# First attention: when the copies of queries and keys are made and moved, by which engine, and when the turned probabilities are read

## The edit

TensorE makes one stack of copies in each of steps 6, 7, 0 and 1 (`copy_out`) in place of two in steps 6 and 7. ScalarE moves the first stack out of PSUM in step 6, VectorE the others at the ends of its steps 7, 0 and 1; before, each engine moved two. ScalarE's copy of turned probabilities moves from behind the exponentials of a step to the head of the next step. `weigh` lags five steps, the tile of turned probabilities has four buffers in place of two, and the copy of the finished output and its projection come one step later.

```diff
-                PT = tb("a_probsT", [P, 2, 4, TPB, P])
+                PT = tb("a_probsT", [P, 4, 4, TPB, P])
...
 # ScalarE
-                        def spread(i, u, s):
-                            e.wait_ge(S["x_psum"], i * 4 + s + 1)
+                        def spread(i, u):
+                            e.wait_ge(S["x_psum"], i * 4 + 1)
                             past(e, S["s_psum"], (i - 1) * NQ)
-                            e.activation(QKX[:, u, s, :, :].rearrange("p a t -> p (a t)"), ps[:, XBANK + 1, :], ACT.Copy).then_inc(S["x_odd"], 1)
+                            e.activation(QKX[:, u, 0, :, :].rearrange("p a t -> p (a t)"), ps[:, XBANK, :], ACT.Copy).then_inc(S["x_even"], 1)
...
                         def step(n, before, cur, ahead):
+                            lagged(evac, 4, n, before, cur)
                             if ahead is not None:
                                 prepare(*ahead, n)
                             if cur is not None:
                                 exps(*cur, n)
-                            lagged(evac, 3, n, before, cur)
-                            if ahead is not None and n in (6, 7):
-                                spread(*ahead, 2 * (n - 6) + 1)
+                            if ahead is not None and n == 6:
+                                spread(*ahead)
...
 # VectorE
-                            if n in (6, 7):
-                                s = 2 * (n - 6)
-                                e.wait_ge(S["x_psum"], i * 4 + s + 1)
-                                past(e, S["s_psum"], (i - 1) * NQ)
-                                e.tensor_copy(QKX[:, u, s, :, :].rearrange("p a t -> p (a t)"), ps[:, XBANK, :]).then_inc(S["x_even"], 1)
+
+                        def spread(i, u, s):
+                            e.wait_ge(S["x_psum"], i * 4 + s + 1)
+                            past(e, S["s_psum"], (i - 1) * NQ)
+                            e.tensor_copy(QKX[:, u, s, :, :].rearrange("p a t -> p (a t)"), ps[:, XBANK + s % 2, :])\
+                             .then_inc(S["x_odd"] if s % 2 else S["x_even"], 1)
...
-                            past(e, S["pv_done"], i * NQ + q - 1)
+                            past(e, S["pv_done"], i * NQ + q - 3)
...
                         def finish(i, u, n):
-                            if n == 4:
+                            if n == 5:
...
                                 prepare(*ahead, n)
+                            if ahead is not None and n == 7:
+                                spread(*ahead, 1)
+                            if cur is not None and n in (0, 1):
+                                spread(*cur, n + 2)
...
 # TensorE
                             if n in (6, 7):
-                                for s in (2 * (n - 6), 2 * (n - 6) + 1):
...
+                                copy_out(i, n - 6)
+
+                        def copy_out(i, s):
+                            if s == 0:
+                                e.wait_ge(S["low_ready"], i + 1)
+                                e.wait_ge(S["rot_k"], i + 1)
+                            elif s == 1:
+                                e.wait_ge(S["vm_ready"], i * 4 + 4)
+                            else:
+                                e.wait_ge(S["x_odd"] if s % 2 else S["x_even"], i * 2 + 1)
+                            for x in range(2):
+                                for m, part in enumerate((QKh, QKl)):
+                                    ins = e.matmul(ps[:, XBANK + s % 2, x * SEQ:(x + 1) * SEQ], copies[:, s, 2 * x + m, :], part[:, x, :],
+                                                   start=(m == 0), stop=(m == 1))
+                            ins.then_inc(S["x_psum"], 1)
...
                         def finish(i, u, n):
-                            if n == 5:
+                            if n == 6:
...
                         def step(n, before, cur, ahead):
                             if cur is not None:
                                 scores(*cur, n)
+                                if n in (0, 1):
+                                    copy_out(cur[0], n + 2)
...
                             lagged(turn, 3, n, before, cur)
-                            lagged(weigh, 4, n, before, cur)
+                            lagged(weigh, 5, n, before, cur)
```

More of the change, by code:

```diff
@@ L487, in evac @@
                             e.wait_ge(S["pT_psum"], 2 * (i * NQ + q) + 2)
-                            past(e, S["pv_done"], i * NQ + q - 1)
-                            e.activation(PT[:, q % 2, 2:4, :, :].rearrange("p a b c -> p (a b c)"), ps[:, TBANK + 1, :], ACT.Copy).then_inc(S["pT_odd"], 1)
+                            past(e, S["pv_done"], i * NQ + q - 3)
+                            e.activation(PT[:, q % 4, 2:4, :, :].rearrange("p a b c -> p (a b c)"), ps[:, TBANK + 1, :], ACT.Copy).then_inc(S["pT_odd"], 1)
                         def finish(i, u, n):
@@ L547, in evac @@
                             e.wait_ge(S["pT_psum"], 2 * (i * NQ + q) + 1)
-                            past(e, S["pv_done"], i * NQ + q - 1)
-                            e.tensor_copy(PT[:, q % 2, 0:2, :, :].rearrange("p a b c -> p (a b c)"), ps[:, TBANK, :]).then_inc(S["pT_even"], 1)
+                            past(e, S["pv_done"], i * NQ + q - 3)
+                            e.tensor_copy(PT[:, q % 4, 0:2, :, :].rearrange("p a b c -> p (a b c)"), ps[:, TBANK, :]).then_inc(S["pT_even"], 1)
                         def finish(i, u, n):
-                            if n == 4:
+                            if n == 5:
                                 e.wait_ge(S["pv_done"], (i + 1) * NQ)
@@ L645, in weigh @@
                                     ins = e.matmul(ps[32 * j:32 * j + 32, OBANK + u, qt * P:(qt + 1) * P], VM[:, u, kb, j, 2 * rp + gp, :],
-                                                   PT[:, q % 2, j, kb, :], start=(q == 0 and kb == 0),
+                                                   PT[:, q % 4, j, kb, :], start=(q == 0 and kb == 0),
                                                    stop=(q == NQ - 1 and kb == TPB - 1), skip_group_check=True)
```

## What the kernel has to compute

```python
q, k, v = (heads(x @ W.T) for W in (Wq, Wk, Wv))      # 16 heads, dk = 8
q, k = _rope(q, sin, cos), _rope(k, sin, cos)
scores = jnp.einsum('bhqd,bhkd->bhqk', q, k) / jnp.sqrt(jnp.float32(dk))
scores = scores + slopes[None, :, None, None] * rel[None, None]   # -|distance| times a slope per head
attn = jax.nn.softmax(scores, axis=-1)
out = jnp.einsum('bhqk,bhkd->bhqd', attn, v)
return merge(out) @ Wo.T
```

## The kernel as it stood

| what | value |
|---|---|
| profiled execution | 2115.32 us, its span 2113.5 us |
| TensorE matmul busy | 1636.0 us (77%) |
| VectorE busy | 1675.7 us (79%) |
| ScalarE busy | 1396.8 us (66%) |
| GpSimd busy | 1149.4 us (54%) |
| 250 to 300 us, inside the first attention | TensorE 42.33, VectorE 38.65, ScalarE 42.93, GpSimd 28.94 us of 50 |

### Its profile

How to read it: one execution, slowest core, us unless ns; L and a number is a source line. 1 busy time by engine, 2 the same in 40 slices (tenths; PEclk the granted TensorE clock), 3 DMA queues, 4 the chain that set the end, 5 groups by cost and what they waited for, 6 DMA issues and landing times. The chain is left out here.

```text
span 2113.5 us, 44750 instructions
## 1 busy us (share of the span) xinstructions
PE 1636.0 (77%) x11768; PEld 1217.4 (58%) x11768; DVE 1675.7 (79%) x4420; ACT 1396.8 (66%) x4344; POOL 1149.4 (54%) x1560
## 2 busy tenths in 40 slices
PE   3888888881899999796999998866666666666476
PEld 2666666660566666583666666664455455555365
DVE  4887777775899998545999996656699999999744
ACT  2988788884687777634777876546755555555545
POOL 1665565661577767104776764000189899999500
PEclk9999999995899999997999999988888888889788
DMA  5000000000000000000000000000233444334001
GB/s 157 18 2 2 2 2 2 1 2 0 1 1 0 0 0 1 1 0 0 2 0 0 0 0 2 1 0 4 86 139 142 152 144 153 145 139 159 20 12 40
DMA packets 28876, 80.90 MB, mean 38 GB/s; under 512 B 6868, under 2 KB 19264, under 8 KB 20416
## 3 DMA queue, kind: packets, MB, share of 16 engines
q1 hardware_dynamic: 28736, 79.44, 10.6%
HBM read 76.81 MB, written 2.62 MB: 38 GB/s over the span
## 5 line engine op out<-in xcount | busy, mean ns | idle before, releaser
L1571 PE MATMUL ps<-Y,ident 128*128 128x256 f32 x1024 | 293.0, 445 | 164.8 <-POOL Y L1455 98.9
L1571 PEld LDWEIGHTS ps<-Y,ident 128*128 128x128 f32 x1024 | 222.7, 225 | 231.4 <-POOL Y L1455 111.8
L760 POOL TENSOR_SCALAR w_probs<-w_probs,w_sum 128x192 f32<-128x192 f32 (+1 forms) x512 | 244.5, 496 | 190.8 <-DVE w_sum L894 190.6
L1497 ACT ACTIVATE ps<-m_dt,m_A 128x255 f32 (+1 forms) x512 | 213.3, 462 | 202.0 <-DVE ps L1528 134.3
L442 POOL TENSOR_SCALAR a_probs<-a_probs,a_sum 128x256 f32<-128x256 f32 x512 | 243.3, 495 | 168.2 <-DVE a_sum L544 168.0
L1449 POOL TENSOR_TENSOR Y<-m_bcb,m_du 128x1024 f32<-128x1024 f32 x128 | 301.1, 2369 | 31.2 <-PE ps L1571 30.5
L811 ACT ACTIVATE w_probs<-w_scores,w_min 128x192 f32<-128x192 f32 (+1 forms) x512 | 212.2, 417 | 100.5 <-DVE w_min L888 99.5
L483 ACT ACTIVATE a_probs<-a_scores,a_min 128x256 f32<-128x256 f32 x512 | 253.6, 501 | 19.2 <-DVE a_min L538 19.2
L538 DVE CUSTOM_DVE_ANT_0 a_scores<-ps,a_dist 128x256 f32<-128x256 f32 x512 | 186.5, 420 | 58.2 <-PE ps L622 32.5
L750 POOL TENSOR_TENSOR w_rs<-w_qk,w_xpos 128x256 f32<-128x256 f32 x256 | 207.3, 840 | 33.0 <-DVE w_qk L864 30.6
L1528 DVE TENSOR_TENSOR_SCAN ps<-ps,Y 128x1024 f32<-128x1024 f32 x96 | 219.7, 2289 | 3.1
(11 more groups left out here) (181 smaller groups left out, 3848.8 us busy)
## 6 DMA issues: line engine op xcount, KB each, us to landing
m_bcb<-m_bc_rows SPq DMA_DIRECT2D x64, 1024.0 KB, 4.6
X<-in_x SPq DMA_DIRECT2D x4, 512.0 KB, 6.6
out_x<-X SPq DMA_DIRECT2D x8, 256.0 KB, 2.3
w_qkv<-in_wqkv SPq DMA_DIRECT2D x2, 768.0 KB, 4.5
a_copies_in<-in_copies SPq DMA_DIRECT2D x1, 1024.0 KB, 7.2
g_w<-in_w SPq DMA_DIRECT2D x2, 341.0 KB
a_rope<-in_rope SPq DMA_DIRECT2D x1, 512.0 KB, 3.8
w_wo<-in_wo SPq DMA_DIRECT2D x2, 256.0 KB, 4.9
```

The lines of the kernel that those rows point to most:

```text
L760: e.tensor_scalar(pr, pr, SM[:, m, s, j:j + 1], 1.0, ALU.mult, ALU.mult).then_inc(S["n_ready"], 1)
L1497: e.activation(decay(k)[:, n * SEQ + 1:(n + 1) * SEQ], DT[:, ch, bass.ds(i, 1), 1:SEQ].rearrange("p a s -> p (a s)"), ACT.Exp, scale=A[:, ...
L1571: ins = e.matmul(ps[:, ABANK + m, ch * SEQ:(ch + 1) * SEQ], ident[:, :], HB[:, k % NH, n, :], start=(k == 0 and n == 0), stop=(k == NPC - ...
```

## On the chip

The kernel now needs 0.66% more time.

The changed kernel takes 2133.0 us (median of 5 runs, 2129.76 to 2134.37), the kernel before 2117.73 us (median of 5, 2113.43 to 2124.55). The ratio is 1.0066, with a 95% interval from 1.0043 to 1.0088: slower by two thirds of a per cent. The profiled execution has a span of 2131.2 us against 2113.5 us.

A forecast was written before the change was run, and what follows sets the result against it. No engine is full in the first attention; waits between engines in step lose the time. 1.03 us of waits removed, against 0.68 us more on VectorE and a new wait, net 0.5 us over 16 sequences, 8 us: 2110 us, between 2099 and 2121.

The forecast's parts named there:

- costs a buffer and nothing else: First attention: reading the probabilities one step later was to cost one buffer and no time.
- that last wait: VectorE's wait for the scores of step 7, 0.68 us in the timeline before, expected to go.
- a new wait in step 0: The scores of step 0 now follow VectorE's last move of a stack; named as a cost, without a size.
- 0.68 us more on VectorE: VectorE takes one more stack move of 0.678 us, part of it in its idle time.
- the 1.03 us won: TensorE's waits in steps 6 and 7: 0.53 us before the fourth stack, 0.50 us before the output projection, each sequence.
- The feared way to the other side: VectorE bounds steps 7 to 3, adding 0.68 us and most of a scores latency per sequence: about 2127 us; slower 0.15.
- TensorE's wait for ScalarE before the fourth stack: 0.53 us a sequence until ScalarE has moved the second stack; the change was to take it away.
- its wait before the output projection: TensorE's 0.50 us a sequence until the operand is copied; to be laid beside the wait for the remainder.
- the chain that prepares the next sequence: ScalarE's idle wait for its sum, then rounding, remainder and first copies, 272.71 to 274.12 us; expected to stay as it was.
- ScalarE's wait of 1.4 us for its sum: ScalarE's idle time in preparing the next sequence, 15.4 us over 11 sequences; the change was to leave it.

## Afterwards

### Why the prediction was wrong

**The main cause: a buffer held one step longer.** The prediction said that reading the probabilities one step later "costs a buffer and nothing else". That is the step that failed. The values of the next sequence are written by ScalarE in step 4 into one of two buffers, the one whose last reader is the multiplication of the sequence before the current one. With four steps of lag that reader ran in TensorE's step 3 and no idle time stood before the write; with five it runs at the end of step 4. ScalarE, which comes to its step 4 earlier, stood about 1.9 us each time (18.8 us in 10 waits from 150 to 450 us). The prediction had priced the new buffers of probabilities and not looked for the other buffer that the same instruction releases. Two runs show it from both sides: the kernel before with the later reading alone took 2145.24 us (1.0106 of before), and the changed kernel with the values written one step later, nothing else altered, took 2107.39 us instead of 2133.0. With that same edit the kernel before with the later reading took 1.0008 of the time of the kernel before, no difference.

**How a wait of 1.9 us on ScalarE became a loss.** The wait ran on. After it ScalarE did its exponentials first and the copy of turned probabilities behind them, so TensorE's transposes in step 5 stood 1.75 us for that copy. TensorE was busy 0.26 of 2 us, and from 257 to 260 us its granted clock was 0.50 (1.2 GHz). A group of eight transposes took 1.91 us there and 1.04 us a step later, VectorE waited 0.99 us for it, and then 1.33 us for the scores of step 7. The prediction expected that last wait, 0.68 us before, to go, and it had no term for TensorE's clock. With the values written later the granted clock over 150 to 450 us rose from 0.89 to 1.00. The Trainium skill, TensorE: Matmul & The Clock Gate, Part 1, says that "the default state is throttled, and activity releases the throttle"; the trace agrees, with 0.50 behind the idle stretch and 0.99 once TensorE had been at work again. No run takes the clock's part away alone, but one sequence of the changed kernel shows its size: there the same wait of 1.74 us was followed by a granted clock of 1.00, and from its end to the scores of the next step 0 it took 8.19 us, as against 9.77 us with the low clock. These 1.6 us of one stretch are as much as the later write of the values gives back in a sequence inside a round. (The clock fell behind those scores instead, so the whole sequence that follows was no shorter.)

**The second cause, foreseen and sized too small.** The prediction named a new wait in step 0, where the scores follow VectorE's last move of a stack, but gave it no price: with 0.68 us more on VectorE, part of it in idle time, it was to leave 0.5 us of the 1.03 us won. In the trace TensorE stands 1.43 us before these scores. With the second stack made and moved one step earlier, the wait for the values' buffer left in place, a sequence inside a round fell from 27.5 to 26.3 us and the kernel to 2111.51 us; the clock then fell in step 6 of every other sequence only, so part of the kernel's gain goes with the clock. With the values written later in both kernels, and a clock of 1.00 inside the rounds in both, the same edit took a sequence from 25.9 to 25.1 us: 0.8 us is what the wait for the stack costs without the clock.

**The feared way to the other side was not it.** The prediction's strongest rival had VectorE become the bound, the whole of one more move of 0.68 us and most of the scores' latency added to each sequence, with 2127 us. That this lies near the measured time is chance: it knew nothing of the values' buffer. What it had in part is the wait of the scores for a move of VectorE, the second cause. With the values written later and the second stack earlier VectorE still moves three of the four stacks, and a sequence takes 25.1 us as against 25.2 us before; the kernel took 2094.61 us. So the longer work of VectorE shows no net cost; the place of one of its moves did.

**What was right.** TensorE's wait for ScalarE before the fourth stack and its wait before the output projection, 1.03 us a sequence together, did go: neither has a row after the change. But with both edits, which take the two new waits away too, a sequence inside a round is no shorter than before. Either these 1.03 us were not on what sets its length, or something took them back, as VectorE's third move or TensorE's waits for ScalarE's copy, 18.2 us from 150 to 450 us in that run; no run separates the two. Nor did the chain that prepares the next sequence stay as it was, as the prediction had it: ScalarE's wait of 1.4 us for its sum went because it now lost 1.9 us in front of it. With the values written later it is back, 10.4 us in 11 waits.

**The sum.** Eight sequences inside the rounds grew by 2.4 us each, from 201.1 to 220.7 us together; the sequences that cross a turn of the loop and the last ones changed by less than a microsecond in sum. The last output copy of the first attention came 19.4 us later, and the span of the whole kernel grew by 17.7 us. That the turns stayed the same is a balance as well: with the values written later alone the five sequences across a turn fell from 151.7 to 138.3 us, so about half of what the held buffer cost lay there, hidden by a gain. With both edits the last output copy comes at 455.88 us, 17.3 us earlier than before the change, and 15.5 of these lie at the turns: the five sequences across a turn take 27.2 to 28.0 us instead of 29.4 to 32.4. Part of this goes with the clock, which reads 0.84 to 0.94 over these sequences before the change and 1.00 over four of the five with both edits; TensorE's longest wait for VectorE at the turn fell from 3.6 to 0.6 us. Which part of the change shortens the turn was not isolated; it is not the later reading, since the kernel before with that part and the values written later has 30.7 to 32.0 us there.

### What to carry to other kernels

When a reader is moved a step later, list every buffer that its completion releases, not only the one whose copies were added: here the operand on the other side of the matmul had two buffers and became the bound. The Trainium skill, Perfetto Trace Analysis, section Optimization Strategy, says that a gap which repeats on the engine that should be saturated can mean too little room for the next tile, the buffer count being one reason; the trace agrees as to the buffer, with about 1.9 us before the same write in every sequence, though ScalarE was not the busiest engine. Moving that write one step cost no memory and gave 25.6 us back (a third buffer was not run), so look at the step of the writer as well as at the count of buffers.

### What the runs showed of the hardware that was not expected

A wait of about 1.74 us on TensorE, once in a sequence of 27.5 us, was followed by some 3 us at a granted clock of 0.50 in nine of ten sequences of the changed kernel. It was not in the tenth, nor in every other sequence of the run with the second stack earlier; nor was the wait of 1.43 us before the scores inside the rounds, behind which the clock read 1.00. So the length of the wait alone does not tell whether the clock falls, and the runs leave open what does. In the kernel before, with waits of up to 0.77 us, the clock stayed at 1.00 inside the rounds. Two waits of different engines in different steps added up almost fully: 1.6 and 1.2 us alone, 2.4 us together.
